# Four-stage block with two attentions and two ternary feed-forwards: value matrix stationary in the head attention, copied bias in the first feed-forward, full-height product in the first attention

## Chip, cores and metric

One of the eight cores of a Trainium2 chip runs the whole kernel. The metric is the device time of one execution in microseconds; "TensorE", "VectorE", "ScalarE", "GpSimd" and "SyncE" are the core's engines, PE, DVE, ACT, POOL and SP in the profile.

## The reference, cut to what matters

The input x is 128 x 64 x 128, the context of the same shape. Each layer adds to x.

```python
x = x + A(layernorm(x), ctx)        # gelu(n c^T) * (n c^T) @ c, with c = ctx of the same sequence
x = x + B(layernorm(x))             # bit_linear -> depthwise conv of 3 taps over the sequence, + conv_b -> silu -> bit_linear
x = x + C(layernorm(x), ctx, ctx)   # attention, 16 heads of 8, rope, alibi
x = x + D(layernorm(x))             # bit_linear -> gelu -> bit_linear

# A, with x1 = x2 since both weights are ctx
x1 = einsum('eth,efh->etf', x, w1); x2 = einsum('eth,efh->etf', x, v1)
out = einsum('etf,efh->eth', gelu(x1) * x2, w2)
# B
h = depthwise_conv1d(bit_linear(x, w1), conv_w, conv_b); out = bit_linear(silu(h), w2)
# C
scores = einsum('bqhd,bkhd->bhqk', q, k) * scale + slopes * (j - i)
out = einsum('bhqk,bkhd->bqhd', softmax(scores), v)
```

bit_linear rounds its input to 8 bits by row and its weight to -1, 0, 1 times one scale.

## The kernel before

The 8192 rows of x stay in SBUF as X, 64 tiles of 128 rows (two sequences of 64). Four tiles are a group, so each stage runs over 16 groups, stage after stage: A, B, C, D. Every engine runs its own program of bodies, `body(i, c)` for group i, each body holding that engine's work on several groups at different depths; semaphores alone tie the engines together, and the order on an engine is the order in which the body is written. `run_stages` writes out the first and last groups and runs the middle ones in a loop of four bodies.

**A (`a_body` of each engine).** TensorE, per group: output matmuls of group i-1 (`ps` bank 3 from `hbd` and the context, L890), the product of group i (bank 2, eight of 64x64, L899), the context's transposes (bank 1, L905) and those of n (bank 0, L909) for group i+1. VectorE: statistics of i+2 (L347), the addition to X (L380), the gated product into the diagonal halves of `hbd` (L385, two instructions of 64 rows), the copy nT of 128x512 (L373). ScalarE: gelu (L711), copy cT (L714), normalised rows n (`ln_apply`, L703).

**B (`ffn("B")`).** The convolution is folded into the first weights: `convT` holds three taps as an upper and a lower f16 half. For a tile, TensorE runs nine matmuls of 128x512 (L937) and then one for the bias, ones33 by bias33 (L940), into the tile's own bank `HBANK[t]`; then the second matmuls of the tile four before (`mm2`, L960) and the transposes of the tile three before (`tr_back`, L951); once a group also `front` (L923). ScalarE: silu into h (L743), hqT (L749), vT (`front`, three copies, L732), n. VectorE: `add_out` (L457), quantising the next group (L401 to L429), per tile the row maximum habs (L434) and its scale (L440, L442), statistics. GpSimd quantises h (L585). `weight_evac` on ScalarE copies the transposed weights at the end of A, and TensorE's `weights_there` waits for it.

**C (`c_stage`).** For tile T in one round, TensorE: transposes of k (T+1), scores s1 (T, L1015), transposes of q (L985), second scores s2 (T-2, L1032) from which the exponentials come, and the value product `av` (T-3, L1043): eight matmuls in f32, each with a head pair's exponentials pT (128 keys and heads by 128 queries) stationary and 96 columns of `vx` moving, into bank 6 or 7. `vx` holds the values of two heads with a column of ones, so that the sums come with them. VectorE, per tile: `evac_k` (kbd, L486, two), `maxima` (qp, L494), `inverse_sums` (rden, L500), `normalise` (O, L509, four instructions of 64 rows and 64 columns), and in two of four tiles half of the statistics, in the third the moments (`ln_moments`). ScalarE: `evac_qq` (L806), `exps` (pT, L811), `high_q`, `high_k`, `values` (vx, L795, two copies of 64x512), n. GpSimd: rope, low parts, the addition to X (L640).

D is B without the convolution.

Of the kernel before, what the change touches and what calls it, by code (L numbers as in the profile page):

```python
# [25 lines left out]
G = 4  # L26
# [4 lines left out]
VW = 2 * (2 * HD + 1)  # L31
AVN = 96
# [61 lines left out]
def program(nc, x, ctx_, w1a, conv_w, conv_b, w2a, w1b, w2b, tab, pads, out, stages="ABCD"):  # L94
# [12 lines left out]
    with es:  # L107
# [21 lines left out]
        bias33 = sb("bias33", [33, HID], F16)  # L129
        wk = sb("wk", [P, 2, 3, CH, D], F16)  # L130
# [40 lines left out]
        vx = sb("vx", [P, 2, G, HEADS // 2 * VW + AVN - VW])  # L171
# [4 lines left out]
        rden = sb("rden", [P, 2, HEADS // 2, 2])  # L176
# [11 lines left out]
        w_tr, w_ev = sem("w_tr"), sem("w_ev")  # L188
        out_sem = sem("out_sem")
# [15 lines left out]
        a_ntr, a_ctr, a_nT, a_cT = sem("a_ntr"), sem("a_ctr"), sem("a_nT"), sem("a_cT")  # L205
# [14 lines left out]
        c_rden, c_o, c_vx = sem("c_rden"), sem("c_o"), sem("c_vx")  # L220

# [67 lines left out]
        def _(v):  # L289
            V = nc.vector  # L290
            V.memset(ones[:, :], 1.0)
            V.memset(hbd[:, :, :], 0.0)
# [99 lines left out]
            def ffn(s):  # L392
# [42 lines left out]

                def hid_scale(i, t, tiles):
# [44 lines left out]
            def c_stage():  # L481
# [15 lines left out]

                def inverse_sums(T, t):
                    v.wait_ge(c_av, T + 1)
                    V.reciprocal(rden[:, t % 2, :, :], values_out(t)[:, :, :, 2 * HD]).then_inc(c_rden, 1)  # L500

                def normalise(T, p, t, i):
# [41 lines left out]
        def _(g):  # L544
# [131 lines left out]
            def value_constants():  # L676
# [3 lines left out]
                for b in range(2):  # L680
                    POOL.memset(vx[SEQ * b:SEQ * (b + 1), :, :, 0:HEADS // 2 * VW].rearrange(
                        "p a t (h w) -> p (a t) h w", w=VW)[:, :, :, b * (2 * HD + 1) + 2 * HD], 1.0).then_inc(zeros, 1)
# [7 lines left out]
        def _(a):  # L690
# [15 lines left out]
            def a_body(i, c):  # L706
                p = c % 2
                if there(i):
# [3 lines left out]
                if there(i + 1):  # L712
                    a.wait_ge(a_ctr, i + 2)
# [416 lines left out]
```

## Time and profile before

| | us |
|---|---|
| median of 3 runs | 698.91 |
| lowest and highest | 696.68, 699.06 |
| the profiled execution | 700.49 |
| its span | 698.7 |
| busy in the span: TensorE, VectorE, ScalarE, GpSimd | 576.8, 571.7, 505.7, 425.9 |
| A, main part | from 31 to 93 |
| B | from 99 to 297 |
| C | from 300 to 565 |
| D | from 565 to 697 |

A row of busy time by stretch gives the stretch, its length, then busy us and (xcount) for TensorE's matmuls, its weight loads, VectorE, ScalarE and GpSimd, then the granted clock, the DMA share and GB/s. A row of a timeline or of the chain begins with the start in us and the duration in us; "L937" is the line of the kernel before. "[1.59 <-ACT h L743]" is idle time of the engine just before, and what ended it. Matmuls and weight loads have rows of their own; an f32 matmul has two records. The granted clock is a share of 2.4 GHz: 1.00 and 0.50 are its two levels.

### The profile page before, as it was taken

Reading aid. Unit: us, or ns where it says so; the run is one execution under the profiler, and the core shown is the slowest. Engines: PE = TensorE matmul, PEld = TensorE weight load, DVE = VectorE, ACT = ScalarE, POOL = GpSimd, SP = SyncE. Lnnn points to the kernel's source line nnn. Section 1 sums busy time; section 2 is a strip of 40 time slices with the busy share of each in tenths; the row PEclk is TensorE's granted clock in tenths of the full one; section 3 lists DMA queues with packets and bytes.
Section 4 is the critical chain, followed back from the end, with each engine's and each line's share of the span. In section 5 each row is a group of like instructions: output and inputs, shape, how many; then the busy total and the mean of one; then the engine's idle time right before and its main releaser. Section 6 shows DMA issues by size and latency. Waiting matters only on the chain.

```text
span 698.7 us, 21093 instructions
## 1 busy us (share of the span) xinstructions
PE 576.8 (83%) x7334; PEld 406.1 (58%) x7334; DVE 571.7 (82%) x2027; ACT 505.7 (72%) x844; POOL 425.9 (61%) x682
## 2 busy tenths in 40 slices
PE   2567749999999999759989799999999948776675
PEld 2456624444444444338878688888888835444443
DVE  4789966787878785586999879999999668989984
ACT  3347667777777877567978678888887558889884
POOL 5222234545454543796878858888876048888874
PEclk9779969999999999957999989999999875558656
DMA  9912120000000000000100000000000000111111
GB/s 260 287 47 63 44 61 1 2 1 1 0 0 2 0 2 0 1 16 18 33 18 18 19 18 18 18 17 18 4 3 3 2 1 16 46 31 30 35 43 46
DMA packets 33178, 21.75 MB, mean 31 GB/s; under 512 B 1729, under 2 KB 30913, under 8 KB 33090
## 3 DMA queue, kind: packets, MB, share of 16 engines
q1 hardware_dynamic: 31216, 19.50, 9.6%
q8 instruction: 57, 0.93, 0.6%
q10 hardware_dynamic: 1874, 1.06, 0.5%
q14 instruction: 31, 0.25, 0.1%
HBM read 16.36 MB, written 4.19 MB: 29 GB/s over the span
## 4 chain that ended last, share of the span: by engine, by line
PE 40%; DVE 30%; issue 12%; POOL 7%; ACT 6%; DMA 3%; SPq 1%; DVEq 1%; ACTq 0%; POOLq 0%
PE ps L937 17%; DVE qp L494 7%; DVE kbd L486 6%; PE ps L1043 5%; PE ps L960 5%; DVE O L509 4%; DVE stats L347 4%; PE ps L951 3%; PE ps L940 3%; DMA X<-in_x 3%; ACT hqT L749 2%; PE ps L985 2%; POOL hq L585 2%; PE ps L923 2%; POOL vhl L576 2%
## 5 line engine op out<-in xcount | busy, mean ns | idle before, releaser
L937 PE MATMUL ps<-convT,vT 128*128 128x512 f16 x576 | 137.5, 384 | 1.2 <-ACT vT L732 1.2
L1043 PE MATMUL ps<-vx,pT 128*128 128x96 f32 x1024 | 134.5, 287 | 0.0
L703 ACT ACTIVATE n<-X,nbias,rstd 128x128 f32<-128x128 f32 (+1 forms) x256 | 105.1, 483 | 33.7 <-POOL nbias L554 33.3
L1043 PEld LDWEIGHTS ps<-vx,pT 128*128 128x128 f32 x1024 | 123.9, 198 | 2.6
L434 DVE TENSOR_REDUCE habs<-h 128x1 f32<-128x512 f32 x128 | 85.5, 680 | 47.7 <-ACT h L743 37.9
L552 POOL TENSOR_TENSOR rstd<-veps,mhalf 128x4 f32<-128x4 f32 x64 | 64.7, 1011 | 70.7 <-DVE veps L363 61.8
L806 ACT COPY qqT<-ps 128x1024 f16<-128x1024 f16 (+1 forms) x66 | 65.0, 985 | 43.5 <-PE ps L985 42.4
L585 POOL TENSOR_SCALAR hq<-h,hs 128x512 f16<-128x512 f32 x128 | 88.6, 693 | 10.1
L749 ACT ACTIVATE hqT<-ps 128x512 f16<-128x512 f16 x128 | 76.0, 594 | 21.5 <-PE ps L951 19.2
L937 PEld LDWEIGHTS ps<-convT,vT 128*128 128x128 f16 x576 | 52.9, 99 | 57.9 <-ACT vT L732 5.2
L960 PE MATMUL ps<-wT,hqT 128*128 128x128 f16 x512 | 61.1, 254 | 22.8 <-ACT hqT L749 22.6
L494 DVE TENSOR_REDUCE qp<-ps 128x16 f16<-128x1024 f32 x64 | 78.2, 1221 | 0.8 <-PE ps L1015 0.8
L743 ACT ACTIVATE h<-ps,wscale 128x512 f32<-128x512 f32 x64 | 43.9, 686 | 45.2 <-PE ps L940 37.0
L960 PEld LDWEIGHTS ps<-wT,hqT 128*128 128x128 f16 x512 | 35.4, 110 | 66.5 <-ACT hqT L749 50.3
L486 DVE TENSOR_SCALAR kbd<-ps,tables 128x512 f16<-128x512 f16 x128 | 56.1, 480 | 19.3 <-PE ps L985 17.8
L811 ACT ACTIVATE pT<-ps 128x1024 f32<-128x1024 f32 x64 | 65.9, 1029 | 2.8 <-PE ps L1032 2.8
L347 DVE BATCH_NORM_STATS2 stats<-X 128x6 f32<-128x128 f32 (+1 forms) x256 | 56.8, 280 | 9.4 <-DMA X<-in_x 7.1
L951 PE MATMUL ps<-pad,hq 128*128 128x128 f16 x512 | 61.0, 253 | 3.3 <-POOL hq L585 3.1
L509 DVE TENSOR_TENSOR O<-ps,rden 64x64 f32<-64x64 f32 x256 | 56.9, 222 | 5.8
L568 POOL TENSOR_TENSOR vhl<-vq,vhl 128x512 f16<-128x512 f32 x16 | 18.5, 1156 | 57.3 <-DVE vhl L429 43.9
L584 POOL TENSOR_TENSOR hr<-hinv,wscale 128x1 f32<-128x1 f32 x128 | 24.4, 191 | 44.4 <-DVE hs L442 39.2
L640 POOL TENSOR_TENSOR X<-X,O 128x512 f32<-128x512 f32 (+1 forms) x16 | 20.3, 1268 | 47.0 <-DVE O L509 47.0
(105 smaller groups left out, 1159.1 us busy)
## 6 DMA issues: line engine op xcount, KB each, us to landing
ctxb<-in_ctx SPq DMA_DIRECT2D x32, 256.0 KB, 3.0
out<-X SPq DMA_DIRECT2D x16, 256.0 KB, 2.3
wall<-in_L_ffn_w ACTq DMA_DIRECT2D x4, 256.0 KB
qp<-in_operand_pads SPq DMA_DIRECT2D x8, 128.0 KB, 4.2
kp<-in_operand_pads SPq DMA_DIRECT2D x8, 128.0 KB, 3.1
X<-in_x SPq DMA_DIRECT2D x1, 512.0 KB, 5.4
tables<-in_rope_tables SPq DMA_DIRECT2D x1, 321.0 KB, 5.9
pad<-in_operand_pads SPq DMA_DIRECT2D x1, 288.0 KB, 17.0
```

The lines of the kernel that those rows point to most:

```text
L347: o = V.bn_stats(stats[:, t, :], xt_(i, t))
L434: V.tensor_reduce(habs[:, t:t + 1], h[:, t, :], AX.X, ALU.max, apply_absolute_value=True).then_inc(w["h_chain"], 1)
L486: o = V.tensor_scalar(kbd[:, u, :, :, x, :].rearrange("p r b j -> p (r b) j"), bank16(4)[:, 0:HID].rearrange("p (u j) -> p u j", j=SEQ), h ...
L494: V.tensor_reduce(qp[:, p, t, :, 28].rearrange("p (r f x) -> p f r x", f=2, x=2), ps[:, 0:2, :].rearrange("p f (r x j) -> p f r x j", x=2, ...
L509: o = V.tensor_tensor(O[SEQ * b:SEQ * (b + 1), p, t, :].rearrange("p (h w d) -> p h w d", w=2, d=HD)[:, :, hp, :], values_out(t)[src, :, b ...
L585: POOL.tensor_scalar(hq[:, t, :], h[:, t, :], hs[:, t:t + 1], HALF_MAGIC, ALU.mult, ALU.add).then_inc(w["h_q"], 1)
L703: o = S.activation(n[:, p, t, :], xt_(i, t), ACT.Identity, bias=nbias[:, p, t:t + 1], scale=rstd[:, p, t:t + 1])
L749: S.activation(hqT[:, k, :, :], bank16(3)[:, k * HID:(k + 1) * HID].rearrange("p (c q) -> p c q", c=CH), ACT.Copy, bias=-HALF_MAGIC).then_ ...
L937: T_.matmul(hid, vT[:, p, tap, vh, 2 * t:2 * t + 2, :].rearrange("p b q -> p (b q)"), convT[:, wh, tap, :], start=first_mm, stop=False)
L951: o = T_.transpose(bank16(3)[:, (k * CH + c) * P:(k * CH + c + 1) * P], hq[:, t, c * P:(c + 1) * P], ident16)
L960: o = T_.matmul(ps[:, 4 + p, t * D:(t + 1) * D], hqT[:, k, c, :], wt2[:, c * P:(c + 1) * P], start=(c == 0), stop=(c == CH - 1))
L1043: o = T_.matmul(ps[:, 6 + k, q * VW:q * VW + AVN], pT[:, k, at:at + P], vx[:, p, t, q * VW:q * VW + AVN], start=True, stop=True)
```

## The change

Three parts of it belong to A, B and C.

- **A**: the gated product goes into `hg` (128 x 4 x 64) in one instruction of all 128 rows, and the output matmuls become eight of 64 rows by 64 columns with 128 moving. The four transposes of n are spread over two banks, 0 and 4; VectorE copies the first half of nT, ScalarE the second. cT gets two buffers, and its transposes and copy move to the front of the body; the last of the four transposes waits for the gated product.
- **B**: the bias matmul per tile goes. Once, four matmuls put the bias into the four banks, and `bias_evac` on ScalarE copies it to `biasb`. Later groups start from a copy of `biasb` into the bank (`seed`), on ScalarE for tiles 0 and 2, on VectorE for 1 and 3, and all nine matmuls accumulate.
- **C**: `vx` is laid out by head pair and sequence with two columns of ones; it is now the stationary side with 32 columns, pT moves 64 columns, and sixteen matmuls write transposed values to bank 6. VectorE copies them to `OT`, TensorE transposes them back into bank 7 (`tr_o`, two), and VectorE reads sums and values there, normalising in one instruction. s2 writes its scores with the keys' halves across partitions. `values` on ScalarE is four copies of half the width.

```diff
-                    for b in range(2):
-                        r = slice(SEQ * b, SEQ * (b + 1))
-                        o = V.tensor_tensor(hbd[r, :, SEQ * b:SEQ * (b + 1)], ps[r, 2, 0:G * SEQ].rearrange("p (t q) -> p t q", t=G),
-                                            g1[r, :, :], ALU.mult)
-                    o.then_inc(a_h, 1)
+                    V.tensor_tensor(hg[:, :, :], ps[:, 2, 0:G * SEQ].rearrange("p (t q) -> p t q", t=G), g1[:, :, :], ALU.mult).then_inc(a_h, 1)
...
+                def seed(i, t):
+                    V.tensor_copy(ps[:, HBANK[t], :], biasb[:, :]).then_inc(seed_v, 1)
...
+                        if t % 2 and there(i + 1):
+                            seed(i, t)
...
+                def evac_o(T, t):
+                    v.wait_ge(c_av, T + 1)
+                    wait(v, c_otr, T - 1)
+                    V.tensor_copy(OT[:, t % 2, :, :].rearrange("p s q -> p (s q)"), ps[:, 6, 0:2 * P]).then_inc(c_OT, 1)
...
                 def inverse_sums(T, t):
-                    v.wait_ge(c_av, T + 1)
+                    v.wait_ge(c_otr, T + 1)
...
                     v.wait_ge(c_rden, T + 1)
-                    for b in range(2):
-                        for hp in range(2):
-                            src = slice(SEQ * hp, SEQ * (hp + 1))
-                            o = V.tensor_tensor(
-                                O[SEQ * b:SEQ * (b + 1), p, t, :].rearrange("p (h w d) -> p h w d", w=2, d=HD)[:, :, hp, :],
-                                values_out(t)[src, :, b, HD * hp:HD * (hp + 1)],
-                                rden[src, t % 2, :, b:b + 1].broadcast_to([SEQ, HEADS // 2, HD]), ALU.mult)
-                    o.then_inc(c_o, 1)
+                    V.tensor_tensor(O[:, p, t, :].rearrange("p (q x d) -> p q x d", x=2, d=HD),
+                                    values_out()[:, :, 0:2 * HD].rearrange("p q (x d) -> p q x d", x=2),
+                                    rden[:, t % 2, :, :].unsqueeze(3).broadcast_to([P, PAIRS, 2, HD]), ALU.mult).then_inc(c_o, 1)
...
+                if there(i + 1):
+                    a.wait_ge(a_ctr, i + 2)
+                    S.copy(cT[:, 1 - p, :, :], ps[:, 1, :].rearrange("p (t q) -> p t q", t=G)).then_inc(a_cT, 1)
                 if there(i):
                     a.wait_ge(a_x1, i + 1)
                     wait(a, a_h, i)
                     S.activation(g1[:, :, :], ps[:, 2, 0:G * SEQ].rearrange("p (t q) -> p t q", t=G), ACT.Gelu_apprx_tanh).then_inc(a_g, 1)
                 if there(i + 1):
-                    a.wait_ge(a_ctr, i + 2)
-                    S.copy(cT[:, :, :], ps[:, 1, :].rearrange("p (t q) -> p t q", t=G)).then_inc(a_cT, 1)
+                    a.wait_ge(a_ntr, i + 2)
+                    S.copy(nT[:, 2:4, :], ps[:, 4, 0:2 * P].rearrange("p (t q) -> p t q", t=2)).then_inc(a_nT2, 1)
...
+                def seed(T, t):
+                    a.wait_ge(w["hid_act"], T + 1)
+                    S.copy(ps[:, HBANK[t], :], biasb[:, :]).then_inc(seed_a, 1)
...
+            def bias_evac():
+                a.wait_ge(bias_mm, 1)
+                S.copy(biasb[:, :], ps[:, HBANK[0], :]).then_inc(w_ev, 1)
...
             def weights_there():
                 t_.wait_ge(w_ev, 1)
                 t_.wait_ge(bias_in, 16)
+                for t in range(G):
+                    o = T_.matmul(ps[:, HBANK[t], :], ones33[:, :], bias33[:, :], start=True, stop=True)
+                o.then_inc(bias_mm, 1)
...
+                        wait(t_, seed_v if t % 2 else seed_a, 2 * (i - 1) + t // 2 + 1)
...
-                        T_.matmul(hid, ones33[:, :], bias33[:, :], start=False, stop=True).then_inc(w["hid"], 1)
+                        o.then_inc(w["hid"], 1)
...
                     t_.wait_ge(c_exp, T + 1)
-                    wait(t_, c_o, T - 1)
-                    for q in range(HEADS // 2):
-                        at = ((q % 2) * 4 + q // 2) * P
-                        o = T_.matmul(ps[:, 6 + k, q * VW:q * VW + AVN], pT[:, k, at:at + P], vx[:, p, t, q * VW:q * VW + AVN],
-                                      start=True, stop=True)
+                    wait(t_, c_OT, T)
+                    for half in range(2):
+                        for b in range(2):
+                            for u in range(4):
+                                q = 4 * half + u
+                                at = ((q % 2) * 4 + q // 2) * P + b * SEQ
+                                w = (b * PAIRS + q) * VW
+                                o = T_.matmul(ps[VROWS * u:VROWS * (u + 1), 6, half * P + b * SEQ:half * P + (b + 1) * SEQ],
+                                              vx[:, p, t, w:w + VROWS], pT[:, k, at:at + SEQ], start=True, stop=True)
                     o.then_inc(c_av, 1)
+                def tr_o(T, k):
+                    t_.wait_ge(c_OT, T + 1)
+                    wait(t_, c_o, T)
+                    for half in range(2):
+                        o = T_.transpose(ps[:, 7, half * P:(half + 1) * P], OT[:, k, half, :], ident)
+                    o.then_inc(c_otr, 1)
```

TensorE in C, one round before (L985 transposes of k and q, L1015 s1, L1032 s2, L1043 the value product):

```order
L985 MATMUL ps<-pad,kp 128x128 x4
L1015 MATMUL ps<-kbd,qqT 64x128 x16
L985 MATMUL ps<-pad,qp 128x128 x8
L1032 MATMUL ps<-qqT,kbd 64x64 x32
L1043 MATMUL ps<-vx,pT 128x96 x8
```

and the same round now, where `tr_o` is L1089 and the value product L1081:

```order
L1018 MATMUL ps<-pad,kp 128x128 x4
L1048 MATMUL ps<-kbd,qqT 64x128 x16
L1018 MATMUL ps<-pad,qp 128x128 x8
L1066 MATMUL ps<-qqT,kbd 64x64 x32
L1089 MATMUL ps<-tables,OT 128x128 x2
L1081 MATMUL ps<-pT,vx 32x64 x16
```

The two transposes belong to the tile before the one whose value product follows them. VectorE in C, one round before:

```order
L486 TENSOR_SCALAR kbd<-ps,tables 128x8x64 x2
L494 TENSOR_REDUCE qp<-ps 128x2x4x2
L500 RECIPROCAL rden<-ps 128x16
L509 TENSOR_TENSOR O<-ps,rden 64x8x8 x4
L347 ISA
L347 BN_STATS stats<-X 128x6
```

and now, with the copy of the values (L507) ahead of everything else in the round:

```order
L507 COPY OT<-ps 128x256
L489 REGISTER_ALU
L492 TENSOR_SCALAR kbd<-ps,tables 128x8x64 x2
L500 TENSOR_REDUCE qp<-ps 128x2x4x2
L514 RECIPROCAL rden<-ps 128x16
L520 TENSOR_TENSOR O<-ps,rden 128x128
```

The copy waits for the value product that ends TensorE's round before. ScalarE in the second half of a body of B now (L754 silu, L764 hqT, L743 vT, L760 the new copy into PSUM):

```order
L754 ACTIVATE h<-ps,wscale 128x512
L764 ACTIVATE hqT<-ps 128x512
L760 COPY ps<-biasb 128x512
L743 COPY vT<-ps 128x16x63
L743 COPY vT<-ps 128x1024
L751 REGISTER_ALU
L754 ACTIVATE h<-ps,wscale 128x512
L743 COPY vT<-ps 128x16x63
L764 ACTIVATE hqT<-ps 128x512
```

The copy for tile 2 stands between its hqT and the first vT of the next group.

## Rows read from the trace of the kernel before

**Rows 1.** Busy time by stretch: A, B, C, and two stretches of D.

```profile
45.00:85.00 40.00, 30.37 (x351) 25.70 (x349) 37.55 (x154) 27.86 (x65) 12.06 (x20) 1.00 0.21 60
105.00:285.00 180.00, 178.05 (x1194) 85.91 (x1194) 138.90 (x570) 135.04 (x226) 87.58 (x166) 1.00 0.00 1
412.00:530.00 118.00, 109.88 (x2365) 97.59 (x2365) 112.52 (x325) 99.36 (x142) 98.06 (x108) 1.00 0.05 14
640.00:650.00 10.00, 5.50 (x57) 3.17 (x57) 9.38 (x34) 8.89 (x19) 8.39 (x22) 1.00 0.18 52
605.00:690.00 85.00, 61.24 (x457) 37.79 (x454) 73.90 (x275) 72.24 (x139) 68.08 (x160) 0.68 0.12 35
```

**Rows 2.** Timeline, one group of A: start us, us, engine, line.

```profile
60.48 0.87 DVE L347 BATCH_NORM_STATS2 stats<-X 128x6 f32 x4
...
63.52 1.16 PE L890 MATMUL ps<-ctxb,hbd 128*128 128x128 f32 x8 [0.94 <-DVE hbd L385]
63.60 1.65 ACT L703 ACTIVATE n<-X,nbias,rstd 128x128 f32 x4 [0.84 <-POOL nbias L554]
64.22 0.87 DVE L347 BATCH_NORM_STATS2 stats<-X 128x6 f32 x4
64.61 0.69 PE L899 MATMUL ps<-nT,cT 128*64 128x64 f32 x16
65.22 0.66 PE L905 MATMUL ps<-tables,ctxb 128*128 128x128 f32 x4
```

**Rows 3.** Chain of waits, B: start us, us, what.

```profile
187.04 1.94 PE ps L937 x9
188.99 0.32 PE ps L940
...
189.86 1.94 PE ps L937 x9
...
192.67 0.45 PE ps L923 x8
```

**Rows 4.** Timeline, VectorE in the same group of B.

```profile
196.14 0.69 DVE L434 TENSOR_REDUCE habs<-h 128x1 f32<-128x512 f32 x1 [1.59 <-ACT h L743]
```

**Rows 5.** Groups of instructions by line, whole span: busy us, mean ns, idle before.

```profile
L385 DVE TENSOR_TENSOR hbd<-ps,g 64x256 f32<-64x256 f32 x32 | 13.4, 419 | 3.2 <-ACT g L711 2.9
...
L373 DVE COPY nT<-ps 128x512 f32<-128x512 f32 x16 | 11.1, 692 | 4.4 <-PE ps L909 4.0
...
L429 DVE CAST vhl<-vq 128x512 f16<-128x512 f32 x16 | 6.8, 428 | 0.6
...
L711 ACT ACTIVATE g<-ps 128x256 f32<-128x256 f32 x16 | 6.1, 382 | 8.8 <-PE ps L899 7.9
...
L795 ACT COPY vx<-ctxb 64x512 f32<-64x512 f32 x32 | 20.3, 635 | 6.4 <-PE ps L1043 6.2
```

**Rows 6.** Chain of waits, one group of C.

```profile
433.17 0.88 DVE kbd L486 x2
...
445.49 0.88 DVE kbd L486 x2
...
447.69 0.22 DVE O L509
...
448.65 0.88 DVE kbd L486 x2
```

**Rows 7.** Chain of waits, last groups of C, paced by TensorE.

```profile
528.39 1.96 PE ps L1043 x16
...
531.47 0.38 PE ps L1032 x32
531.85 1.96 PE ps L1043 x16
```

**Rows 8.** Chain of waits, first matmuls of B and a late value product.

```profile
100.74 4.00 PE ps L937 x9
...
545.45 3.66 PE ps L1043 x16
```

More of the change, by code:

```diff
@@ L30 @@
 SLOT = 32
-VW = 2 * (2 * HD + 1)
-AVN = 96
+PAIRS = HEADS // 2
+VW = 2 * HD + 2
+VROWS = 32
 EPS = 1e-5
@@ L175, in program @@
         pT = sb("pT", [P, 2, 2 * HID])
[L176 removed]
+        OT = sb("OT", [P, 2, 2, P])
+        rden = sb("rden", [P, 2, PAIRS, 2])
         O = sb("O", [P, 2, G, D])
@@ L522, in body @@
                         gn, t1 = later(i, t, 1)
+                        if there(i - 1):
+                            evac_o(T - 4, t)
                         if there(gn):
@@ L763, in body @@
                             back(T - lag, (t - lag) % 2)
+                        if s == "B" and t % 2 == 0 and there(i) and there(i + 1):
+                            seed(T, t)
                         if t == 1 and there(i + 2):
@@ L882, in weights_there @@
                 t_.wait_ge(bias_in, 16)
+                for t in range(G):
+                    o = T_.matmul(ps[:, HBANK[t], :], ones33[:, :], bias33[:, :], start=True, stop=True)
+                o.then_inc(bias_mm, 1)
             def a_body(i, c):
                 p = c % 2
-                if there(i - 1):
+                if there(i + 1):
+                    t_.wait_ge(a_ctx[(c + 1) % CBUF], 16 * nth(i + 1, (c + 1) % CBUF))
+                    wait(t_, a_cT, i + 1)
+                    for t in range(G):
+                        if t == G - 1 and there(i - 1):
+                            t_.wait_ge(a_h, i)
+                            wait(t_, x_done["A"], i - 1)
+                        o = T_.transpose(ps[:, 1, t * P:(t + 1) * P], ctxb[:, (c + 1) % CBUF, t, :], ident)
+                    o.then_inc(a_ctr, 1)
+                elif there(i - 1):
                     t_.wait_ge(a_h, i)
                     wait(t_, x_done["A"], i - 1)
+                if there(i - 1):
                     for t in range(G):
-                        o = T_.matmul(ps[:, 3, t * D:(t + 1) * D], hbd[:, t, :], ctxb[:, (c - 1) % CBUF, t, :], start=True, stop=True)
+                        for b in range(2):
+                            r = slice(SEQ * b, SEQ * (b + 1))
+                            o = T_.matmul(ps[r, 3, t * D:(t + 1) * D], hg[r, t, :], ctxb[r, (c - 1) % CBUF, t, :], start=True, stop=True)
                     o.then_inc(a_o, 1)
@@ L1025, in s2 @@
                     for r in range(4):
-                        for x in range(2):
-                            at = (r * 2 + x) * SEQ
-                            for b in range(2):
-                                c = slice(SEQ * b, SEQ * (b + 1))
+                        for b in range(2):
+                            at = (r * 2 + b) * SEQ
+                            c = slice(SEQ * b, SEQ * (b + 1))
+                            for x in range(2):
+                                keys = slice(SEQ * x, SEQ * (x + 1))
                                 for f_ in range(2):
                                     rows = slice(2 * SLOT * f_, 2 * SLOT * (f_ + 1))
-                                    o = T_.matmul(ps[c, 2 + f_, at:at + SEQ], kbd[rows, t, r, b, x, :], qqT[rows, k, 1, r, c],
+                                    o = T_.matmul(ps[keys, 2 + f_, at:at + SEQ], kbd[rows, t, r, b, x, :], qqT[rows, k, 1, r, c],
                                                   start=True, stop=True)
@@ L1071, in body @@
                             s2(T - 2, t % 2, ts)
+                        if there(i - 1):
+                            tr_o(T - 4, t % 2)
                         gm, tm = later(i, t, -3)
```

52 lines of the change are left out of this document (25 added, 27 removed).

## The prediction

> **What bounds the kernel now.** I read three views in turn: busy time by stretch, the order of time inside one round of each stage, and the chain of waits. The stages are A (first attention, 16 groups), B (first feed-forward), C (head attention) and D (second feed-forward). By stretch [rows 1], VectorE is busy 94% of A (37.55 of 40 us) and 95% of C (112.52 of 118), TensorE 99% of B (178.05 of 180), and in D three engines share the load. So one edit can pay in A or C only through VectorE, and in B only through TensorE.
>
> A: one group is 64.22 - 60.48 = 3.74 us of VectorE, with no idle time in it [rows 2]. B: one tile is 189.86 - 187.04 = 2.82 us of TensorE, of which 0.32 is the bias matmul; with one front of 0.45 a group is 4 x 2.82 + 0.45 = 11.7 us [rows 3]. VectorE waits 1.59 us in such a group, for ScalarE, and nowhere else [rows 4]: it needs 10.1 us itself. C: a tile without statistics is 448.65 - 445.49 = 3.16 us of VectorE, a group 448.65 - 433.17 = 15.48 us [rows 6]. TensorE needs 531.85 - 528.39 = 3.46 us for a tile, 1.96 of it the value product [rows 7].
>
> **Stage A.** VectorE: the two half-height gated products (0.42 us each) become one over 128 rows and 256 columns, about 0.42, and its nT copy is halved, 0.69 to about 0.42 by the gated product's row of the same width [rows 5]. It needs 3.74 - 0.42 - 0.27 = 3.05 us. ScalarE gets the other half, about 0.38 (the gelu's 128x256 [rows 5]). What is late next is ScalarE: gelu 0.38, then a wait of 0.2 for the transposes of n behind the product, nT 0.38, four n of 1.65 [rows 2], cT 0.6 (a copy of 512 columns on ScalarE takes up to 0.64 [rows 5]), and gaps of about 0.15: 3.35 us. The loop over the product is near it: gated product 0.42, one transpose 0.17 (a quarter of 0.66 [rows 2]), output matmuls 1.16, first product 0.69, gelu 0.38, hand-overs 0.3: 3.1 us. So a group is 3.35, a gain of 0.39. The stretch at this pace holds 12 groups: **-4.7 us**. The added cT wait sits ahead of the gelu on ScalarE; cT has two buffers and its transposes come first on TensorE, so it is ready.
>
> **Stage B.** Out go 0.32 us of TensorE per tile: its group would be 10.45. In come four copies of 128x512 f32 from SBUF to PSUM per group, two on VectorE, two on ScalarE. No row shows such a copy. Bounds for VectorE: 0.43 (SBUF to SBUF) and 0.69 (PSUM to SBUF) [rows 5]. I take 0.67, since PSUM is one end. VectorE then needs 10.1 + 1.34 = 11.45 us and becomes the bound; ScalarE goes from 75% busy (135.04 of 180 [rows 1]), 8.8 us, to 8.8 + 2 x 0.6 = 10.0 (0.64 with its overlap [rows 5]). Of the 1.25 us freed per group only 11.7 - 11.45 = 0.27 is kept; 14.4 groups run at this pace: **-3.9 us**. The Trainium skill ("VectorE: DVE Perf Modes", "Why PSUM operands drop a tier") says a copy with f32 in PSUM runs at one element a cycle. By the other end of the bounds the group would be 10.95 and the gain 11 us. The waits for seeds on TensorE hide: a bank is seeded in one group and used in the next.
>
> At the start of B the bias is made once by four matmuls after the weights are out. TensorE is at 1.2 GHz there, nine matmuls of this width take 4.00 us [rows 8], so four take 1.8, and ScalarE waits for them and then copies 0.6, with one n of 1.65 and the first vT queued behind: **+2.3 us**. In the last four tiles, where TensorE alternates with ScalarE, 0.3 us each goes: **-1.0**.
>
> **Stage C.** VectorE, per tile: four narrow normalising instructions (448.65 - 447.69 = 0.95 with their gaps [rows 6]) go, one of 128 columns at about 0.29 and one copy of 128x256 at 0.42 come: 3.16 becomes 2.93 with a hand-over more. That is -0.23 a tile, 0.92 a group of 15.48. TensorE: eight matmuls with 128 stationary and 96 moving columns become sixteen with 32 and 64. Bounds: 0.4 us (32 matmuls of s2 take 0.38 [rows 7]) and 1.3 (16 records of the same 64 moving f32 columns take 0.64 to 0.69 in A [rows 2], and here are 32); I take 0.8. Two f32 transposes, 0.33, come. TensorE: 1.50 + 0.33 + 0.8 = 2.6 us, at most 3.1: no bound any more. The new waits: VectorE's copy of the values stands ahead of the k copy and the maxima, and needs the value product that ends TensorE's round before; the round is over some 0.4 us before VectorE comes to it. The reciprocal needs the transposes, which TensorE reaches 2.3 us after the maxima before, VectorE 3.0. The values' copies on ScalarE go from two of 0.64 to four of about 0.43: +0.4 of a group, ScalarE then 13.4 of 14.55 (99.36 of 118 now [rows 1]): tight, still below.
>
> The DVE-paced stretches, 326 to 398 and 409 to 511 us, hold 11.2 groups: -10.3. From 511 to 534 TensorE sets the pace with 3.46 a tile, seven tiles at 2.95: -3.5. Where the chain goes through value products at the start, behind the loop's end and over the last tiles, eight of them (three at the half clock with 3.66 [rows 8], the others 1.96) shrink to 1.5 and 0.8, less 0.35 for each transposes: about -11 by the rows; VectorE and ScalarE take over parts of it, and the tail ends with one copy and one transpose more. I take **-8.6**. C: **-22.4**.
>
> D is untouched. Sum: -4.7 - 3.9 + 2.3 - 1.0 - 22.4 = -29.7. The profiled execution took 700.49 us (span 698.7), 1.6 over the median 698.91: 700.5 - 29.7 = 670.8. Forecast **671 us**, chance 0.42.
>
> **Rivals.**
> 1. *A gains nothing* (0.18). The output matmuls of A become 64 rows by 64 columns, both halves of the rows into one PSUM bank. If the halves run one after the other, 16 records at the 0.12 us of today's eight take 1.9 us, the loop becomes 3.8 us, and A stays at 3.74: 676. For it: no row shows two row halves sharing a bank; s1 and s2 give each half its own. The Trainium skill ("TensorEngine Tiling (Array Packing)", "Gotcha 1: PSUM Pressure") says different row tiles cannot access one bank at the same time.
> 2. *Cheap seeds* (0.12). At 0.43 us B gains 11 instead of 4: 664.
> 3. *The value product is not shorter* (0.09), 1.96 again: TensorE 1.50 + 0.33 + 1.96 = 3.8 a tile, 15.2 a group. C keeps 0.3 x 11.2 = 3 of the 10, and the TensorE-paced tiles lose 2 + 3 where they gained 12: 695.
> 4. *Seeds jam B* (0.08). ScalarE's seed stands between act and the fronts, TensorE waits for the fronts: if a group is 12.2 us, +7 in place of -4: 682.
> 5. *The clock falls in C* (0.11), **slower**. A stays at 1.00 with TensorE 76% busy (30.37 of 40), D at 1.00 shows 55% (5.50 of 10) and does not stay there: its mean is 0.68 [rows 1]. C would have 2.6 of 3.64 us, 71%, nearer A. At 1.2 GHz the product took 3.66 against 1.96, 1.87 times [rows 8]; a tile of 2.6 becomes 4.7, over today's 3.87 mean. It decides from 3.87 on. With two thirds of the groups at the half clock: 11.2 x (0.64 x 3.3 - 0.36 x 0.92) = +20, the starts as now, A and B -7: 713.
>
> **How the numbers follow.** Rivals 1 to 4 lie between 664 and 695; the range **660 to 692** takes in the likeliest case, rivals 1, 2 and 4 and the bounds of the seeds and the value product. What is left out is rival 5 and half of rival 3 (695 is its worse half), 0.15. A measurement of this kernel can tell 0.5%, 3.5 us. Faster by more: 0.42 + 0.18 + 0.12 + 0.08 and half of rival 3, 0.84; within: the other half of rival 3, 0.05; slower: rival 5, 0.11.
>
> **What would show it.** A: VectorE statistics 3.35 us apart, idle before the gated product. B: seeds on VectorE at 0.67, no idle of VectorE before habs, groups 11.45 apart, "issue" or seed waits on TensorE. C: kbd pairs 2.95 apart in tile 3, groups at 14.55, the value product under 1.3 us, no idle before the OT copy, granted clock near 1.00. I am wrong if C's granted clock is under 0.9, if VectorE idles for value products or transposes in C, or if B's groups are over 11.7.

## The result, and the profile after

The changed kernel takes 649.86 us (median of 4 runs, 648.52 to 651.28), the kernel before 697.79 us beside it: a ratio of 0.9315, 95% interval 0.928 to 0.9349, or 47.9 us less. The forecast was 671, which is 29.7 less, with a range of 660 to 692. The direction is right, the size is not: the time lies 10 us below the range. The profiled execution of the changed kernel has a span of 649.5 us.

Where the 49.2 us between the two spans (698.7 and 649.5) are, read at three marks of both traces: the first convolution matmul of B, the first k transpose of C, and the end of GpSimd's last addition into X in C. The marks are at 100.74, 300.24 and 565.34 us before and at 94.35, 282.80 and 513.78 after.

| | before | after | difference | predicted |
|---|---|---|---|---|
| up to the first convolution of B | 100.7 | 94.4 | -6.4 | -4.7 + 2.3 |
| B | 199.5 | 188.5 | -11.1 | -3.9 - 1.0 |
| C | 265.1 | 231.0 | -34.1 | -22.4 |
| D | 133.4 | 135.7 | +2.4 | 0 |

Busy time by stretch of the changed kernel, one stretch each of A, B and C, answers to [rows 1]. The columns are length, then busy us and instructions of TensorE, its weight load, VectorE, ScalarE and GpSimd, granted clock, DMA share, GB/s:

```profile
51.41:79.06 27.65, 26.00 (x361) 20.02 (x360) 23.79 (x116) 22.95 (x59) 9.63 (x17) 1.00 0.24 68
119.70:185.74 66.04, 62.01 (x460) 34.12 (x458) 62.73 (x247) 59.08 (x103) 34.89 (x66) 1.00 0.00 1
400.00:480.00 80.00, 64.76 (x2330) 48.65 (x2326) 77.47 (x203) 77.68 (x124) 76.64 (x86) 1.00 0.05 14
```

The granted clock is 1.00 in all three, in C with TensorE busy 81%; over the whole of C, whose first 20 us and some stretches between are lower, it is 0.93 in both kernels. In B the bound has gone from TensorE to VectorE (95%, and no idle time before its maxima), as forecast. In C three engines are at 96 to 97%: VectorE, ScalarE and GpSimd. A has 9 groups of 3.07 us in its stretch (before 3.74); VectorE is busy 86% of it, ScalarE 83%, and TensorE 94%. Its groups are 2.9 and 3.25 us in turn. The chain of waits comes back to the same instruction of GpSimd, one of the layer norm, once in two groups:

```profile
66.72 1.01 POOL rstd L560
...
72.89 1.02 POOL rstd L560
...
79.06 1.02 POOL rstd L560
```

Timeline of one tile of C on VectorE, with the start of the next, in the changed kernel (start us, length us, engine, line); it answers to [rows 6]:

```profile
425.84 0.42 DVE L507 COPY OT<-ps 128x256 f32<-128x256 f32 x1
426.19 0.87 DVE L492 TENSOR_SCALAR kbd<-ps,tables 128x512 f16<-128x512 f16 x2
426.97 1.22 DVE L500 TENSOR_REDUCE qp<-ps 128x16 f16<-128x1024 f32 x1
428.10 0.25 DVE L514 RECIPROCAL rden<-ps 128x16 f32<-128x16 f32 x1
428.45 0.29 DVE L520 TENSOR_TENSOR O<-ps,rden 128x128 f32<-128x128 f32 x1
428.66 0.48 DVE L351 BATCH_NORM_STATS2 stats<-X 128x6 f32<-128x128 f32 x2
429.06 0.41 DVE L507 COPY OT<-ps 128x256 f32<-128x256 f32 x1
```

A tile without statistics, from its OT copy to the next instruction behind its normalising, takes 434.90 - 432.17 = 2.73 us, for 3.16 in [rows 6]:

```profile
432.17 0.41 DVE L507 COPY OT<-ps 128x256 f32<-128x256 f32 x1
...
434.69 0.29 DVE L520 TENSOR_TENSOR O<-ps,rden 128x128 f32<-128x128 f32 x1
434.90 0.14 DVE L361 COPY spare<-stats 128x1 f32<-128x1 f32 x1
```

Read the first two columns together. The OT copy at 425.84 is 0.42 long, but the next instruction starts 0.35 behind its start. The normalising instruction is 0.29 long and takes 0.21. Where nothing has to be waited for, instructions of VectorE overlap the one before by 0.07 to 0.09 us, so **what an instruction costs its engine is the step to the next start, not its length**. I priced everything I added by its length. This is theory S (start to start), and the rival, D, is that lengths count and the rest of the gain comes from somewhere else.

The same view of B, around one seed of VectorE:

```profile
180.07 0.67 DVE L438 COPY ps<-biasb 128x512 f32<-128x512 f32 x1
180.65 0.86 DVE L351 BATCH_NORM_STATS2 stats<-X 128x6 f32 x4
```

The seed's length is the 0.67 I had taken; its step is 0.58. The length is then no surprise, but most groups are 10.98 us and not 11.45. The two seeds of a group account for 0.18 of that. More lies in the pair of maxima with its scales. Its start and the statistics behind it, in the kernel before:

```profile
189.81 0.68 DVE L434 TENSOR_REDUCE habs<-h 128x1 f32<-128x512 f32 x1
...
191.95 0.87 DVE L347 BATCH_NORM_STATS2 stats<-X 128x6 f32 x4
```

And the start of the same pair now, with the seed at 180.07 behind it:

```profile
178.08 0.68 DVE L434 TENSOR_REDUCE habs<-h 128x1 f32<-128x512 f32 x1
```

That is 2.14 us before and 1.99 now.

TensorE's timeline of the changed kernel, in C:

```profile
430.41 0.44 PE L1089 MATMUL ps<-tables,OT 128*128 128x128 f32 x2
430.77 0.66 PE L1081 MATMUL ps<-pT,vx 128*32 128x64 f32 x32
```

And in A:

```profile
62.18 1.09 PE L928 MATMUL ps<-ctxb,hg 64*64 64x128 f32 x16
```

The value product, 1.96 us in [rows 7], is 0.66. In A the eight output matmuls of two row halves (16 records), which write one PSUM bank, take 1.09 us, no more than the four full ones before (8 records, 1.16 in [rows 2]): rival 1 is out.

### The profile page after: what moved, and what is told of

It reads as the page before. It is cut to its first block, busy times and chain, and to the rows that moved or that the text cites. A ratio compares the mean times of both kernels' runs of the same rounds, so it can differ in the third digit from the quotient of the medians.

```text
span 649.5 us, 23697 instructions
## 1 busy us (share of the span) xinstructions
PE 496.7 (76%) x8554; PEld 323.9 (50%) x8554; DVE 547.4 (84%) x1912; ACT 523.6 (81%) x923; POOL 426.7 (66%) x682
## 3 DMA queue, kind: packets, MB, share of 16 engines
q1 hardware_dynamic: 31216, 19.50, 10.4%
## 4 chain that ended last, share of the span: by engine, by line
DVE 29%; POOL 25%; issue 16%; ACT 13%; PE 10%; DMA 3%; DVEq 1%; SPq 1%; POOLq 0%; ACTq 0%
DVE habs L434 6%; POOL rb L625 4%; POOL rstd L560 4%; POOL ra L620 4%; ACT n L711 3%; DVE stats L351 3%; DMA X<-in_x 3%; DVE X L463 3%; PE ps L993 2%; ACT hqT L764 2%; PE ps L971 2%; POOL kr L641 2%; POOL hq L593 2%; DVE qp L500 2%; POOL qr L633 2%
## 5 line engine op out<-in xcount | busy, mean ns | idle before, releaser
L971 PE MATMUL ps<-convT,vT 128*128 128x512 f16 x576 | 139.1, 385 | 4.4 <-ACT vT L743 4.2
L434 DVE TENSOR_REDUCE habs<-h 128x1 f32<-128x512 f32 x128 | 85.4, 679 | 24.2 <-ACT h L754 13.1
L764 ACT ACTIVATE hqT<-ps 128x512 f16<-128x512 f16 x128 | 76.1, 595 | 21.6 <-PE ps L984 19.5
L993 PEld LDWEIGHTS ps<-wT,hqT 128*128 128x128 f16 x512 | 40.0, 110 | 69.6 <-ACT hqT L764 54.4
L492 DVE TENSOR_SCALAR kbd<-ps,tables 128x512 f16<-128x512 f16 x128 | 55.6, 475 | 11.3 <-PE ps L1018 11.2
L1018 PE MATMUL ps<-pad,kp 128*128 128x128 f16 x256 | 26.5, 229 | 45.4 <-POOL qp L660 18.6
L754 ACT ACTIVATE h<-ps,wscale 128x512 f32<-128x512 f32 x64 | 43.8, 685 | 21.4 <-PE ps L971 19.3
L743 ACT COPY vT<-ps 128x1008 f16<-128x1008 f16 (+1 forms) x48 | 46.6, 1011 | 0.0
L1018 PE MATMUL ps<-pad,qp 128*128 128x128 f16 x512 | 42.9, 230 | 4.5 <-ACT pT L828 3.4
L984 PEld LDWEIGHTS ps<-pad,hq 128*128 128x128 f16 x512 | 42.7, 116 | 5.3 <-POOL hq L593 5.0
L1081 PE MATMUL ps<-pT,vx 128*32 128x64 f32 x2048 | 43.4, 226 | 0.9 <-issue 0.9
```

Of the source, the lines that this page charges most:

```text
L434: V.tensor_reduce(habs[:, t:t + 1], h[:, t, :], AX.X, ALU.max, apply_absolute_value=True).then_inc(w["h_chain"], 1)
L764: S.activation(hqT[:, k, :, :], bank16(3)[:, k * HID:(k + 1) * HID].rearrange("p (c q) -> p c q", c=CH), ACT.Copy, bias=-HALF_MAGIC).then_ ...
L971: o = T_.matmul(hid, vT[:, p, tap, vh, 2 * t:2 * t + 2, :].rearrange("p b q -> p (b q)"), convT[:, wh, tap, :], start=False, stop=(tap, wh ...
L984: o = T_.transpose(bank16(3)[:, (k * CH + c) * P:(k * CH + c + 1) * P], hq[:, t, c * P:(c + 1) * P], ident16)
L993: o = T_.matmul(ps[:, 4 + p, t * D:(t + 1) * D], hqT[:, k, c, :], wt2[:, c * P:(c + 1) * P], start=(c == 0), stop=(c == CH - 1))
L1018: o = T_.transpose(bank16(bank)[:, half * HID + r * P:half * HID + (r + 1) * P], src[:, p, t, 4 * r:4 * r + 4, :].rearrange("p h s -> p (h ...
```

## The experiments

All times are medians beside runs of the kernel before on the same chip. The ratio to the kernel before is given with each, with its 95% interval; the changed kernel's is 0.9315. The kernel before took 696 to 700 us beside them, so kernels are best compared by ratio, or by the marks in their traces.

**One stage at a time.** e1, e2 and e3 are the kernel before with the hunks of the diff that belong to A, to B or to C, and no other edit.

> The kernel before with the change in stage A alone (full-height gated product, split nT copy, two cT buffers, context transposes ahead). Theory S, a short instruction of VectorE or ScalarE costs the step from its start to the next start, which is shorter than its duration: the group of A goes from 3.74 to about 3.07 us as in the changed kernel, 12 groups, -8.0 us, so about 690. Rival D, an instruction costs its duration and the rest of the gain comes from the parts together: group 3.35, -4.7 us, about 693. TensorE's row halves serializing in a bank: about 698.

> The kernel before with the change in stage B alone (bias seeds). S: group 11.7 to 10.98 over 14.4 groups, -10.4 us, and up to +2.3 us at the start for the bias matmuls and their evacuation, so -8 to -10 us, about 689. D, as the prediction had it: group 11.45, -2.6 us in all, about 695.

> The kernel before with the change in stage C alone (stationary values, OT, full-height normalising). S: group 15.48 to 13.0 to 13.3 as in the changed kernel, -32 to -34 us, about 665; D: group 14.55, -22.4 us, about 675. If the three parts do not depend on each other, the three differences add up to -47.9 us within 2 us; if a part gained only beside another, the sum is off by over 4 us.

Measured: e1 687.37 us (ratio 0.9873, 0.9815 to 0.9931), e2 689.90 (0.9887, 0.9837 to 0.9938), e3 664.64 (0.9521, 0.9471 to 0.9572), the kernel before 696.42. The differences are -9.1, -6.5 and -31.8 and add up to -47.4, against -47.9 for the whole. Each has an interval of some 4 us to either side, so the medians alone leave room for 6 us of dependence; the marks of the traces are sharper. A alone: first convolution of B 8.5 us earlier. B alone: that mark 2.2 us **later**, for the bias matmuls and their copy, where the prediction had +2.3; the rest of B 10.7 us shorter. C alone: 36.1 us shorter, for 34.1 in the whole. So -8.5 + 2.2 = -6.3 is the -6.4 of the table: the parts hardly depend on each other. These three do not yet test the price of an instruction, as S's groups were read off the changed kernel; e6 and e14 do. D itself is not edited in any of the kernels of this study (e9 and those built on it replace two short instructions of its layer norms, 0.17 us by 0.16) and is 130 to 136 us long over them, so its +2.4 is no more than they scatter.

**Does the start row matter?** The four old instructions of 64 rows had no overlap: [rows 6] has four of 0.22 in 0.95. Three kernels split the normalising in two, by rows, by columns, and by columns at half height; e13 leaves the lower half of the rows out.

```
-V.tensor_tensor(O[all rows, 128 columns], ...)
+e5: rows 0-63 x 128 columns, then rows 64-127 x 128 columns
+e6: all rows x columns 0-63, then all rows x columns 64-127
+e13: rows 0-63 x columns 0-63, then rows 0-63 x columns 64-127
```

> The changed kernel with the normalising of C as two instructions of 64 rows each (rows 0 and 64) by 128 columns. Theory S with its second half, that an instruction which starts at another row than the one before it does not overlap it and that the next one does not overlap it either: the second instruction is a whole 0.29 us and the overlaps of 0.08 at three borders go, so the tile of VectorE gets 0.37 to 0.53 longer (from 2.73) and C, 4 tiles in 13 groups, 19 to 27 us longer: 669 to 677. S without that half: each instruction costs 0.21 from start to start, +0.21, about 661. D: +0.29 a tile, 665.

> The changed kernel with the normalising of C as two instructions of 128 rows by 64 columns: also one instruction more, but no change of start row. S: an instruction of 64 columns is 0.22 long and 0.14 from start to start, two are 0.28 where one is 0.21, so +0.07 a tile, 0.3 a group, +4 us at most, about 653. D: +0.15 a tile, 0.6 a group, about 658. If starting at another row costs nothing, e5 and e6 differ by 4 tiles x 0.14 only, 7 us.

> As e6, two normalising instructions of 64 columns each, but of rows 0 to 63 alone (rows 64 to 127 of the attention's result are left at zero), so half height and every start at row 0. If the start row is what cost 0.41 a tile in e5: 0.27 from the first of them to the next instruction as in e6, 651. If the height of 64 rows is: 0.5 or more, and VectorE gets 0.2 to 0.4 a tile longer, 661 to 675.

Measured: e5 677.57 us (0.9687, 0.9623 to 0.9751), e6 651.03 (0.9309, 0.9246 to 0.9372), e13 650.70 (0.9332, 0.9299 to 0.9364). One more instruction a tile costs 28 us or 1 us, depending on where it starts; by the marks C is 28.3 us longer than the changed kernel's in e5, 0.5 in e6 and 0.4 in e13. Timelines of VectorE, the normalising (x2) and the next instruction, first in e5:

```profile
433.79 0.59 DVE L522 TENSOR_TENSOR O<-ps,rden 64x128 f32<-64x128 f32 x2
434.41 0.49 DVE L351 BATCH_NORM_STATS2 stats<-X 128x6 f32 x2
```

In e6:

```profile
430.94 0.36 DVE L522 TENSOR_TENSOR O<-ps,rden 128x64 f32<-128x64 f32 x2
431.21 0.48 DVE L351 BATCH_NORM_STATS2 stats<-X 128x6 f32<-128x128 f32 x2
```

In e13:

```profile
431.69 0.35 DVE L523 TENSOR_TENSOR O<-ps,rden 64x64 f32<-64x64 f32 x2
431.96 0.47 DVE L352 BATCH_NORM_STATS2 stats<-X 128x6 f32<-128x128 f32 x2
```

0.62 us by rows, 0.27 by columns, 0.27 again at half height with every start at row 0, and 0.21 for the one instruction of the changed kernel. By rows the step is 0.41 longer, x 64 tiles = 26 us, which is nearly all of e5's 28. Half height alone costs nothing. By columns the price of one instruction more is 0.06, as theory S had it (0.07), and not the 0.15 of D. The Trainium skill ("VectorE: DVE Perf Modes", "Two Vector instructions with no wait between them") says that a Vector instruction is held until all earlier ones have finished when its input or its output starts in another quarter of the partitions than the last one in the same memory did. The traces agree: 0.62 where the start row changes, 0.27 where it does not.

**The price of a seed**, and where seeds may stand.

```
 e4:  ScalarE seeds tiles 0, 1, 2; VectorE seeds 3
 e7:  ScalarE seeds tiles 0, 2, 3; VectorE seeds 1
 e14: ScalarE seeds tile 0; VectorE seeds 1, 2, 3
 (changed kernel: ScalarE 0, 2; VectorE 1, 3)
```

> The changed kernel with one seed of B moved from VectorE to ScalarE (three of four tiles seeded by ScalarE, one by VectorE). S: VectorE is let off 0.58 a group (its start to start), to 10.40; ScalarE needs 9.75 by its time without idle and gets 0.60 more, 10.35; group 10.4 to 10.5 and 14.4 groups, -7 to -8 us against the changed kernel, about 642. D, in durations: ScalarE holds 11.1 us of durations a group and would hold 11.7, so the group becomes 11.7 and the time about 660.

> As e4, three seeds on ScalarE and one on VectorE, but VectorE keeps tile 1 and ScalarE takes tiles 0, 2 and 3, so that its third seed stands before the first activation of a group, where ScalarE waited 0.49 us for TensorE, and no longer before the layer norm and the activation of tile 2. If e4 was slow because of the place, since the idle time of ScalarE before an activation is time in which TensorE works on tiles that ScalarE itself released: the group is 10.4 to 10.98, 642 to 650. If ScalarE's count alone made it slow (10.24 of work and fixed waits of 1.15): 11.39 as in e4, 657.

> The changed kernel with one seed of B moved from ScalarE to VectorE (one on ScalarE, three on VectorE). VectorE holds B without idle time, so its group grows by the price of a seed: 0.58 by start to start, group 11.56, +8 us, 658; 0.67 by duration, group 11.65, +9.7 us, 660. The two are told apart by the spacing of VectorE's first instruction of a group, not by the time.

Measured: e4 656.97 us (0.9411, 0.9359 to 0.9463), e7 649.15 (0.9297, 0.9235 to 0.9358), e14 654.96 (0.9418, 0.9378 to 0.9458). First VectorE instruction of two groups of B that are five apart, in e14:

```profile
118.87 0.68 DVE L401 TENSOR_REDUCE nabs<-n 128x4 f32<-128x512 f32 x1
...
176.75 0.68 DVE L401 TENSOR_REDUCE nabs<-n 128x4 f32<-128x512 f32 x1
```

In the changed kernel:

```profile
119.70 0.67 DVE L401 TENSOR_REDUCE nabs<-n 128x4 f32<-128x512 f32 x1
...
174.79 0.68 DVE L401 TENSOR_REDUCE nabs<-n 128x4 f32<-128x512 f32 x1
```

57.88 / 5 = 11.58 against 55.09 / 5 = 11.02 us: a seed costs 0.56, near its step of 0.58 and not its length of 0.67. The time rose by 5 us where 8 or 10 were expected, so fewer than my 14.4 groups feel it.

e4 refuted my expectation in both theories: the group became 11.39 us (five steps from 133.41 to 190.35 in the same view), neither 10.4 nor 11.7. ScalarE's waits (engine line, waited for: us in total, times, longest) from 133.41 to 190.35 us, some five groups, in e4:

```profile
ACT h L754 <- PE ps L971: 5.7, 10, 0.6
```

The same of e7:

```profile
ACT h L754 <- PE ps L971: 3.2, 5, 0.6
```

The same of the changed kernel:

```profile
ACT h L754 <- PE ps L971: 5.2, 9, 0.7
```

In e4 ScalarE waits for convolutions before two activations of each group, no less than in the changed kernel, though it has one seed more to do: its 10.24 of work plus 1.14 of waiting is the group. I had counted its idle time as room, and it was not. My reading is that those matmuls start from vT tiles and free banks that ScalarE itself released, so that a seed in front of ScalarE's next step delays both; e7 shows that the place matters, not by which of the two. With the third seed before the first activation of the group (e7) one of the two waits is gone and the group is (184.90 - 130.56) / 5 = 10.87 us. The same count of instructions in another order is worth 8 us. What is left against the changed kernel (ratio 0.9297 for 0.9315) can't be told from no difference.

**What bounds C now?** The next kernels take work from one engine, or from two.

```
 e8:  -POOL.tensor_tensor(xs(i), xs(i), O[:, p, :, :], ALU.add)
      +POOL.tensor_tensor(xs(i)[:, 0:1, :], xs(i)[:, 0:1, :], O[:, p, 0:1, :], ALU.add)
 e11: maxima over keys 0:SEQ // 2 of each head
 e9:  -V.tensor_scalar(nmean[:, k, :], mv[:, :, 0], -1.0, None, ALU.mult)
      +V.tensor_reduce(nmean[:, k, :], mv[:, :, 0:1], AX.X, ALU.add, negate=True)
      (veps: a tensor_reduce over the variance and a column that holds EPS)
 e10: e8 and e9       e12: e9 and e7
 e15: e9, and the memset of qp's column 28 on VectorE, not on GpSimd
 e16: e15 and e7
```

> The changed kernel, but GpSimd's addition into X in C adds only the first of four tiles (the rest of the attention's result is left out): 1.27 us of GpSimd becomes about 0.35. GpSimd's durations add up to 13.18 us a group, VectorE's starts to 13.2, ScalarE's are as close. If GpSimd alone bounds C: group 13.1 to 12.3, -11 us, 639. If VectorE or ScalarE are at the same limit: 13.0 to 13.1, 0 to -2 us, 648 to 650; something between if VectorE's stall behind GpSimd at nmean (0.98 us, duration without it 0.17) gets shorter.

> The changed kernel, with the negated mean and the variance plus epsilon of the layer norms made by VectorE's tensor_reduce in place of tensor_scalar; same results. In C the first of the two took 0.98 us behind GpSimd's addition, 0.17 in B where GpSimd is idle; with GpSimd's addition cut (e8) 0.45 and the group 12.7. If the length is a wait for the port that it shares with GpSimd and a reduction does not take that port, the instruction takes about 0.2 and VectorE's own group falls from 13.2 to 12.4. GpSimd's instructions, which follow each other without a gap, then bound C at 13.0 to 13.1: 647 to 649. If GpSimd does not bind, 12.4 and about 639. If the reduction waits all the same: no difference, 650.

> e8 and e9 together (the attention's result is added for the first of four tiles only): GpSimd 12.3 and VectorE 12.4 a group. If these two alone bound C: 12.4, -0.8 x 14 groups = -11 us, 638. If ScalarE, whose instructions add up to 14.1 us of durations and some 13 from start to start, holds it as well: 12.8 to 13.0, 645 to 649.

> The changed kernel, but the maximum of the scores in C is taken over the first 32 of 64 keys of each head (the other half is left out of it): VectorE's reduction of 1024 columns, 1.22 us, becomes 512, about 0.68, four a group, -2.1 us. VectorE then needs 11.1 a group and is no bound. If GpSimd or ScalarE bound C at 13.0: 646 to 649. If VectorE alone bound it: 11.1 to 11.5, 620 to 626.

Measured: e8 648.62 us (0.9285, 0.9224 to 0.9346), e9 650.91 (0.9343, 0.9311 to 0.9374), e10 644.02 (0.9243, 0.9202 to 0.9283), e11 649.72 (0.9302, 0.9261 to 0.9343). The pace is read from GpSimd's rstd, one a group, six groups apart, first in the changed kernel:

```profile
386.25 1.02 POOL L560 TENSOR_TENSOR rstd<-veps,mhalf 128x4 f32<-128x4 f32 x1 [0.22 <-POOL kr L641]
...
465.10 1.02 POOL L560 TENSOR_TENSOR rstd<-veps,mhalf 128x4 f32<-128x4 f32 x1
```

In e8:

```profile
385.59 1.02 POOL L560 TENSOR_TENSOR rstd<-veps,mhalf 128x4 f32<-128x4 f32 x1 [0.22 <-POOL kr L641]
...
461.86 1.02 POOL L560 TENSOR_TENSOR rstd<-veps,mhalf 128x4 f32<-128x4 f32 x1
```

In e11:

```profile
388.29 1.02 POOL L560 TENSOR_TENSOR rstd<-veps,mhalf 128x4 f32<-128x4 f32 x1 [0.22 <-POOL kr L641]
...
467.26 1.02 POOL L560 TENSOR_TENSOR rstd<-veps,mhalf 128x4 f32<-128x4 f32 x1
```

78.85 / 6 = 13.14 us in the changed kernel, 76.27 / 6 = 12.71 in e8, 78.97 / 6 = 13.16 in e11. Taking 4 x 0.54 us a group from VectorE (e11: the maximum takes 0.69 instead of 1.22) moves nothing; taking 0.8 from GpSimd takes 0.43 off the group. By the marks C is 231.0 us in the changed kernel, 232.9 in e11 and 227.1 in e8, though the median of e8 does not stand clear of the changed kernel's. **GpSimd holds C.** The chain of waits from 400 to 470 us says the same, and what is next. Its shares by engine and line in the changed kernel:

```profile
by line: POOL rb L625 21.7%; POOL ra L620 18.1%; issue 15.2%; POOL qr L633 9.2%; POOL kr L641 9.1%; POOL rstd L560 8.7%; POOL kp L653 8.3%; POOL qp L658 3.5%; POOL X L648 2.7%; POOL qp L660 2.5%; POOL nbias L562 1.3%; POOLq L49 0.4%; POOLq 
```

In e8:

```profile
by line: DVE qp L500 26.0%; DVE kbd L492 17.2%; issue 16.3%; DVE OT L507 6.6%; ACT pT L828 5.3%; DVE stats L351 3.9%; PE ps L1018 3.8%; DVE rden L514 3.6%; ACT qqT L823 2.4%; ACT n L711 2.1%; ACT vx L813 2.0%; DVE mv L363 1.7%; DVE O L520 1
```

In e10:

```profile
by line: issue 24.4%; ACT pT L829 23.8%; ACT qqT L824 16.1%; ACT vx L814 10.4%; ACT n L712 8.3%; ACT qp L795 4.4%; ACT kp L803 3.6%; ACT qp L796 2.5%; ACT kp L804 2.2%; PE ps L1019 2.1%; PE ps L1049 0.8%; ACTq L49 0.8%; ACTq L712 0.5%; ACTq
```

GpSimd first; 0.8 us of it away, VectorE (12.7 a group); its stall away too, ScalarE, again at 12.7. That VectorE and ScalarE come next is read from the chains; no kernel here takes work from ScalarE. My expectation of 12.4 for e10 missed, and its other branch, ScalarE at 12.8 to 13.0, is near. The 4.6 us by which e10's median lies below e8's (2.9 by the ratios) are not C's: by the marks C is 228.0 us in e10, 0.9 longer, and D 132.1 for 136.2.

The stall that e9 takes away, on the timeline of the changed kernel, with GpSimd's instruction beside it:

```profile
435.06 1.26 POOL L620 TENSOR_TENSOR ra<-ctxb,tables 128x512 f32<-128x512 f32 x1
435.37 0.98 DVE L366 TENSOR_SCALAR nmean<-mv 128x4 f32<-128x4 f32 x1
```

The instruction in its place in e9, again with GpSimd's:

```profile
433.21 0.16 DVE L367 TENSOR_REDUCE nmean<-mv 128x4 f32<-128x4 f32 x1
433.21 1.27 POOL L621 TENSOR_TENSOR ra<-ctxb,tables 128x512 f32<-128x512 f32 x1
```

Four elements a row took 0.98 us and ended with the GpSimd instruction that was already running (436.35 and 436.32); as a reduction they took 0.16 beside the same one. That instruction is the rope product ra, and not the addition into X that the expectations of e8 and e9 name. The Trainium skill ("SBUF — State Buffer", "Who interferes with whom") says that a copy, cast or tensor_scalar of VectorE between SBUF operands can take the port pair that it shares with GpSimd, and then one of the two fully blocks, while a reduction never contends; the traces agree with both halves. It gave no time (e9's group is 13.15), since GpSimd held the group anyway.

> e9 with the zeroing of the maxima's column in C (a memset of 128x64, 0.38 us a group) moved from GpSimd to VectorE; same results. GpSimd's group: 13.0 to 13.27 less 0.38 is 12.6 to 12.9; VectorE has 0.6 of idle time for it after e9; ScalarE was full at 12.7 in e10. If GpSimd bounds C: group 12.7 to 12.8, -0.4 x 16 groups = -6 us against e9, about 644. If it doesn't: 650.

> e7 and e9 together, same results: three seeds of B on ScalarE at the places of e7, and the reductions of e9. If both gains are real and independent: -1 to -2 us in B and -1 to -3 us in C, 645 to 648. If C's part falls away: as e7, 649.

> e15 with the seeds of e7, same results: 1 to 2 us less than e15, 641 to 645.

Measured: e15 649.42 us (0.9311, 0.9276 to 0.9346), e12 647.39 (0.9291, 0.9258 to 0.9323), e16 647.96 (0.9300, 0.9274 to 0.9326). e15 missed, and with it e16, which was to be 641 to 645: the group went from 13.14 to 13.07 only. GpSimd's timeline in the changed kernel shows why, and it is my own mistake once more:

```profile
421.68 0.38 POOL L660 MEMSET qp<- 128x64 f16 x1
421.79 1.27 POOL L620 TENSOR_TENSOR ra<-ctxb,tables 128x512 f32<-128x512 f32 x1
```

The memset is 0.38 long and costs a step of 0.11. e12 and e16 are 1 to 2 us below the changed kernel by their ratios, with intervals that overlap its own: none of the versions with the same results is shown to beat it.

## Why the prediction was wrong

- **In short**: the direction was right, and each of the three parts gained what it was meant to gain and more: A 3.8 us more than forecast, B 6.2, C 11.7. The step that failed is the price of VectorE's work. What came in was put at its length (0.67, 0.42, 0.29), where the runs show steps of 0.58, 0.35 and 0.21; and what VectorE already did in a group of B was put at all the time outside the one listed wait, 10.1 us, where it is 9.82.
- **Which engines**: right for B, where VectorE took over from TensorE, and in that TensorE is no bound in C. Wrong for C's new bound: not VectorE at 14.55 but GpSimd at 13.14.
- **A, -4.7 for a measured -8.5**: mis-sized. The group was to be 3.35 us by ScalarE's lengths. It is 3.07. ScalarE's row has a copy of 0.56 followed after 0.47, and four n in 1.65 with the next instruction 1.55 behind their start. The loop over the product, put at 3.1, and TensorE, now busy 94%, are as near. The chain of waits goes another way between the rows of rstd above: GpSimd's rstd (1.02), the four n, cT and gelu on ScalarE, nT, statistics and moments on VectorE, and rstd again, 6.17 us for two groups. The rstd stands in neither of my loops. Which of these sets 3.07 was not tried.
- **Start of B, +2.3**: right, +2.2 in e2.
- **B, -3.9 - 1.0 for -10.7 in e2 and -11.1 in the table**: the step that failed is "VectorE then needs 10.1 + 1.34 = 11.45 us". The seeds step 0.58, not 0.67, 0.2 of the 0.47 that the group is shorter. The other 0.29 is in the 10.1: I had taken all of a group but the one wait of 1.59 for work of VectorE, and it is 10.98 - 1.16 = 9.82. The first pair of maxima with its scales gives 0.15 of it (2.14 and 1.99 us above), the steps ahead of the fourth maximum and of the addition to X some 0.06 each. The price of 0.67 was near one end of my bounds, and the true step lies between the ends. The length of 0.67 is indeed near the 0.69 of the copy out of PSUM and not the 0.43 between SBUF tiles.
- **C, -22.4 for -34.1**: the step that failed is "-0.23 a tile". VectorE's tile went from 3.16 to 2.73, -0.43. The four narrow instructions went with their 0.95, as I had it; the two that came cost 0.21 and 0.35 from start to start, where I had 0.29, 0.42 and a hand-over. Why the old four were so dear, a changing start row, e5 shows. With four tiles, the statistics (0.12 less behind each pair; in e5 they take as long again as before, 0.50 and 0.52) and the moments (0.30 less, mostly a shorter stall behind GpSimd) a group is 15.48 - 13.14 = 2.34 shorter instead of 0.92. Over my 11.2 groups that is 26 of the 34 us; the value products at starts and tails, put at 12.1 together, are left with some 8, by difference and not by a row.
- **The next bound**: "C at 14.55" left no room for GpSimd. In [rows 1] it is busy 98.06 of 118 us, 12.9 of a group of 15.48, and between its own instructions it has hand-overs (0.22 ahead of rstd in its rows above): 13.1, and C has now come down to that. A better count of VectorE would have had to stop there.
- **Rivals**: 1 out (1.09 us for the 16 records). The rule of the Trainium skill cited with it ("TensorEngine Tiling (Array Packing)", "Gotcha 1: PSUM Pressure") costs nothing in that row, so the trace does not agree with it as a price. 2 has the number of B (gain 11, group 10.95) and not the cause: the seeds are not cheap, but the group is short otherwise. That they meet is luck. 3 out (0.66). 4 is out for the changed kernel but is what e4 made happen, with one seed more. 5 out: the clock of C is 1.00 in the stretch above and 0.93 over all of it, as before.
- **The range** took the length of an instruction as a sure thing and put doubt on unseen operations only. The error sat in what I had rows for.

Open: what sets A's 3.07; why e5's groups are unequal (16.1 and 14.8 us in turn, of which 0.9 is the stall beside GpSimd at nmean and veps, 1.37 us in the first kind and 0.48 in the second); and why D differs by up to 6 us from kernel to kernel though its work is the same. Its mean granted clock goes from 0.59 to 0.75, and the shortest D (e1, 130.4 us) has the highest, but e9 with the lowest has 134.1 and e8 at 0.63 has 136.2, so the clock does not explain it alone.

## What to carry to other kernels

Price an instruction by the step from its start to the next one's in a stretch without idle time: here lengths are over by 0.07 to 0.09 us each on VectorE, by 0.09 for a copy of 128x512 on ScalarE, and by 0.27 for a small memset on GpSimd. Instructions of VectorE that begin at the same row follow each other closely; a pair that splits the rows in halves cost 0.41 us a time more than one at full height, where a split by columns cost 0.06. And when one engine gets lighter, add up the steps of all the others before you bank the gain: C came down by 2.3 us a group until GpSimd, idle-looking at 83%, was the bound.

## Not expected of the hardware

- Two normalising instructions on rows 0 and 64 take 0.62 us, both from row 0 on 0.27, at full or half height (e5, e6, e13).
- A tensor_scalar of 128x4 f32 on VectorE takes 0.45 to 0.98 us in the steady groups of C, until the GpSimd instruction beside it has ended, a tensor_reduce of the same 0.16 (e9).
- 32 records of the f32 product with 32 stationary and 64 moving columns take 0.66 us, no more than 16 of that moving width with 64 stationary columns in A (0.64 to 0.69 in [rows 2]).
- A copy of 128x512 f32 from SBUF to PSUM is 0.67 long on VectorE with a step of 0.58.
